# Order of the outer products in a two-level fast matrix product in split fp32

### What is the reference?

```python
def _L0_rec_ref(x, W_enc, b_enc, W_dec, b_dec):
    B, L, D, F = (1024, 2, 1024, 4096)
    f = jax.nn.relu(jnp.einsum('bld,ldf->bf', x, W_enc) + b_enc)
    x_hat = jnp.einsum('bf,lfd->bld', f, W_dec) + b_dec
    return x_hat          # x has 2048 rows (b), all in float32
```

### What was edited?

The outer products of each pass run as O1 O7 O2 O6 O4 O5 O3 in place of O1 O2 O6 O5 O4 O3 O7. S3 and T3 are made for the second one and kept in DRAM; S2 and T2 are made from them for the fourth. No sum is made in DRAM alone any more (S1 and R are gone; S1 is S2 + A11). In the encoder O7's part is spilled to DRAM and added onto two results by accumulating DMAs. The first block of each side is loaded in four pieces, and the first product runs piece by piece, behind 20 matmuls on zeros that start without data. The last block goes to one result only, its four stores on two queues. In the second product and at the start VectorE's order differs a little.

```diff
 PASSES = [("enc", 0), ("enc", 1), ("dec", 0), ("dec", 1)]
 
-O1, O2, O6, O5, O4, O3, O7 = range(7)
-OUTER = [("A11", "B11"), ("A12", "B21"), ("S2", "T2"), ("S1", "T1"), ("A22", "T4"), ("S4", "B22"), ("S3", "T3")]
-
+O1, O7, O2, O6, O4, O5, O3 = range(7)
+OUTER = [("A11", "B11"), ("S3", "T3"), ("A12", "B21"), ("S2", "T2"), ("A22", "T4"), ("S1", "T1"), ("S4", "B22")]
 
 RECIPES = {
-    "A11": ("A11", False, []), "A12": ("A12", False, []), "A22": ("A22", False, []), "S1": ("S1", False, []),
-    "S2": ("A11", True, ["S1"]), "S3": ("A21", True, ["A11"]), "S4": ("S2", True, ["A12"]),
+    "A11": ("A11", False, []), "A12": ("A12", False, []), "A22": ("A22", False, []),
+    "S3": ("A21", True, ["A11"]), "S2": ("S3", True, ["A22"]), "S1": ("S2", False, ["A11"]), "S4": ("S2", True, ["A12"]),
     "B11": ("B11", False, []), "B21": ("B21", False, []), "B22": ("B22", False, []),
-    "T1": ("B11", True, ["B12"]), "T2": ("B12", True, ["R"]), "T3": ("B12", True, ["B22"]), "T4": ("T2", True, ["B21"]),
+    "T3": ("B12", True, ["B22"]), "T2": ("T3", False, ["B11"]), "T4": ("T2", True, ["B21"]), "T1": ("B11", True, ["B12"]),
 }
 
 POSITIONS = 7
...
-def main_buffer(u):
-    return (u // len(OUTER)) % 2
+
+MAIN, OTHER = 0, 1
 
 
 def is_fresh(u):
...
 def target(u):
 
-    m = main_buffer(u)
     o = u % len(OUTER)
-    to = 1 - m if o in (O2, O5) else m
-    onto = 1 - m if o == O3 else m
-    return to, onto
-
-
-FINISH, STORE, ONTO, SPILL = range(4)
+    return MAIN if o in (O1, O6, O5) else OTHER, MAIN
+
+
+FINISH, STORE, ONTO, SPILL, FINISH_ONTO = range(5)
 
 
 def outputs_of(u):
 
     (kind, half), o = what(u)
-    m = main_buffer(u)
     if kind == "enc":
-        return {O2: [(FINISH, 1 - m, "11")], O4: [(SPILL, m, "21")], O3: [(FINISH, m, "12")],
-                O7: [(FINISH, 1 - m, "22"), (FINISH, m, "21")]}.get(o, [])
-    first = ONTO if half else FINISH
-    return {O2: [(first, 1 - m, "11")], O5: [(first, 1 - m, "22")], O4: [(first, m, "21")],
-            O3: [(ONTO if half else STORE, m, "12")], O7: [(ONTO, m, "22"), (ONTO, m, "21")]}.get(o, [])
+        return {O7: [(SPILL, OTHER, "22")], O2: [(FINISH, OTHER, "11")], O4: [(FINISH, OTHER, "21")],
+                O3: [(FINISH, MAIN, "22"), (FINISH, OTHER, "12")]}.get(o, [])
+    if half == 0:
+        return {O7: [(STORE, OTHER, "22"), (STORE, OTHER, "21")], O2: [(FINISH, OTHER, "11")], O4: [(FINISH_ONTO, OTHER, "21")],
+                O5: [(FINISH_ONTO, MAIN, "22")], O3: [(STORE, OTHER, "12")]}.get(o, [])
+    return {O7: [(ONTO, OTHER, "22"), (ONTO, OTHER, "21")], O2: [(ONTO, OTHER, "11")], O4: [(ONTO, OTHER, "21")],
+            O5: [(ONTO, MAIN, "22")], O3: [(ONTO, OTHER, "12")]}.get(o, [])
+
+
+def adds_spilled(u):
+
+    (kind, _), o = what(u)
+    return {O4: OTHER, O3: MAIN}.get(o) if kind == "enc" else None
 
 
 def recipe(u, side):
     (kind, half), o = what(u)
     name = OUTER[o][side]
-    if kind == "enc" and half == 1 and name in ("S2", "S3", "S4"):
+    if kind == "enc" and half == 1 and name[0] == "S":
         return name, (name, False, [])
     return name, RECIPES[name]
 
@@ -103,9 +108,9 @@
 def is_kept(u, side):
     (kind, half), o = what(u)
     name = OUTER[o][side]
-    if kind == "enc" and half == 0 and name in ("S2", "S3", "S4"):
-        return True
-    return name == "T2" or name == "S2" and kind == "dec"
+    if kind == "enc" and name[0] == "S":
+        return half == 0
+    return name in ("T3", "T2", "S3", "S2")
 
 
...
 
 OUTPUT_AT = output_steps()
-FINISH_ORDER = [job for step in sorted(OUTPUT_AT) for job in OUTPUT_AT[step] if job[1] == FINISH]
+FINISH_ORDER = [job for step in sorted(OUTPUT_AT) for job in OUTPUT_AT[step] if job[1] in (FINISH, FINISH_ONTO)]
 FINISHED = {(u, b, s): (i + 1) * NT for i, (u, how, b, c, s) in enumerate(FINISH_ORDER)}
 
-PRE_STEPS = {(0, 0): (1, 2), (1, 0): (2, 2), (1, 1): (7 * POSITIONS + 1, 1), (0, 2): (9 * POSITIONS, 3),
-             (1, 2): (9 * POSITIONS + 1, 3), (1, 3): (11 * POSITIONS, 3), (0, 3): (16 * POSITIONS, 3)}
-PRE_PASSES = [[0, 2, 3], [0, 1, 2, 3]]
-PRE_AT = {}
-for (side, p), (first, apart) in PRE_STEPS.items():
-    for i, b in enumerate(("11", "21" if side == 0 else "12", "12" if side == 0 else "22", "22" if side == 0 else "21")):
-        PRE_AT.setdefault(first + i * apart, []).append((p, side, b))
+SPILLED_AT = {}
+for u_ in range(OUTERS):
+    for s_ in SUBS:
+        if adds_spilled(u_) is not None:
+            at_ = u_ * POSITIONS + (LAST_PART[s_] if adds_spilled(u_) == OTHER else SUB_OF.index(s_)) + 2
+            SPILLED_AT.setdefault(at_, []).append((u_, s_))
 STEPS = PRODUCTS + 12
 
 
...
-        def pre_terms(p, side, b):
-
-            u = p * len(OUTER)
-            if side == 1:
-                return source(u, 1, "R", b), ["B11", "B22"]
-            return source(u, 0, "S1", b), ["A21", "A22"]
-
-        def tail(i):
-
-            side, name = ((0, "spare"), (1, "spare0"))[i]
-            return raw[side][:, SLOT[side][OUTERS - 1][name], :], outputs_of(OUTERS - 1)[i][2]
+        def tail():
+
+            return slot(0, OUTERS - 1, "spare"), result(OUTERS - 1, "12", LAST_BLOCK[1])
+
+        def store_tail(eng, i):
+
+            at, to = tail()
+            for n in range(i, NT, 2):
+                cols = slice(n * N, (n + 1) * N)
+                eng.wait_ge(tail_summed, n + 1)
+                eng.dma_start(to[:, cols], at[:, cols]).then_inc(tail_stored[i], 16)
 
         block = ctx.enter_context(nc.Block())
 
...
-            def copy_pre(p, side, b):
-                to, terms = pre_terms(p, side, b)
-                wait_source(sp, p * len(OUTER), side, terms[0], b)
-                sp.dma_start(to, source(p * len(OUTER), side, terms[0], b)).then_inc(pre_copied[side][b], 16)
-
-            sp.dma_start(a_raw[:, 0, :HALF], xT[0, 0, 0, 0, :, :HALF]).then_inc(first_half[0], 16)
-            sp.dma_start(a_raw[:, 0, HALF:], xT[0, 0, 0, 0, :, HALF:]).then_inc(loaded[0][0], 16)
+            for k in range(KT):
+                cols = slice(k * N, (k + 1) * N)
+                sp.dma_start(a_raw[:, 0, cols], xT[0, 0, 0, 0, :, cols]).then_inc(piece_loaded[0][k] if k < KT - 1 else loaded[0][0], 16)
             for side, b in ((0, "12"), (1, "21"), (0, "21"), (1, "12"), (1, "22"), (0, "22")):
...
-            def add_buffers(u, s):
-
-                m = main_buffer(u)
-                q = u * POSITIONS + LAST_PART[s]
-                wait_evac(pool, q, PAIRS - 1)
-                pool.dma_start(part(1 - m, s), part(m, s), accum_op=ALU.add).then_inc(added[1 - m][s], 16)
-
             def add_spilled(u, s):
-                m = main_buffer(u)
+
+                b = adds_spilled(u)
                 i, j = AT[s]
-                pool.wait_ge(added[1 - m][s], ADDED[u, 1 - m, s])
-                wait_stored(pool, m, s, STORED[of_outer(u, O4), m, s])
-                pool.dma_start(part(m, s), spilled[u // len(OUTER), i, j, :, :], accum_op=ALU.add).then_inc(added[m][s], 16)
+                wait_evac(pool, u * POSITIONS + (LAST_PART[s] if b == OTHER else SUB_OF.index(s)), PAIRS - 1)
+                wait_stored(pool, OTHER, s, STORED[of_outer(u, O7), OTHER, s])
+                pool.dma_start(part(b, s), spilled[u // len(OUTER), i, j, :, :], accum_op=ALU.add).then_inc(added[b][s], 16)
 
             def store_onto(u, how, b, c, s):
 
-                wait_complete(pool, u, b, s)
+                if how == FINISH_ONTO:
+                    pool.wait_ge(finished, FINISHED[u, b, s])
+                else:
+                    wait_complete(pool, u, b, s)
                 wait_stored(pool, UNDER[u, c, s][0], s, UNDER[u, c, s][1])
                 pool.dma_start(result(u, c, s), part(b, s), accum_op=ALU.add).then_inc(final_stored[b][s], 16)
-
-            def add_pre(p, side, b):
-                to, terms = pre_terms(p, side, b)
-                more = source(p * len(OUTER), side, terms[1], b)
-                wait_source(pool, p * len(OUTER), side, terms[1], b)
-                pool.wait_ge(pre_copied[side][b], 16 * (PRE_PASSES[side].index(p) + 1))
-                pool.dma_start(to, more, accum_op=ALU.add, max_dma_last_dim=4 * COLS).then_inc(pre_added[side][b], 16)
 
             for step in range(STEPS):
                 u, pos = divmod(step, POSITIONS)
                 v = u + 1
-                for p, side, b in PRE_AT.get(step - 2, []):
-                    add_pre(p, side, b)
-                q = step - 1
-                w, sub = q // POSITIONS, SUB_OF[q % POSITIONS]
-                if 0 <= q < PRODUCTS and LAST_PART[sub] == q % POSITIONS and what(w)[0][0] == "enc" and w % len(OUTER) == O7:
-                    add_buffers(w, sub)
                 if pos == 1:
                     add_term(v, 0, "11")
                     add_term(v, 1, "11")
...
+            def make_hi_first(c):
+
+                for h in range(KT // 2):
+                    k = c * (KT // 2) + h
+                    at, cols = slice(h * N, (h + 1) * N), slice(k * N, (k + 1) * N)
```

(149 more changed lines are left out.)

29 lines of the change are left out of this document (13 added, 16 removed).

### What does the profiler show before the change?

How to read it: one execution, slowest core, us unless ns; L and a number is a source line. 1 busy time by engine, 2 the same in 40 slices (tenths; PEclk the granted TensorE clock), 3 DMA queues, 4 the chain that set the end, 5 groups by cost and what they waited for, 6 DMA issues and landing times.

```text
span 2182.4 us, 23183 instructions
## 1 busy us (share of the span) xinstructions
PE 2139.5 (98%) x9408; PEld 1768.1 (81%) x9408; DVE 1778.9 (82%) x1344; ACT 1139.2 (52%) x1123; POOL 171.3 (8%) x214
## 2 busy tenths in 40 slices
PE   7997999999999999999999999999999999999998
PEld 6885888888888888888888878888888887888886
DVE  7786889888868978988778889889777878988985
ACT  4563454565656554345575645556544454444542
POOL 0010000110100010000000101000010010000110
PEclk9998999999999999999999999999999999999999
DMA  9999565998998999677795999878785599688886
GB/s 343 308 298 321 174 178 178 297 292 290 276 333 248 310 306 290 212 235 237 221 307 152 311 364 245 263 214 242 246 232 173 157 310 292 185 207 234 231 208 142
DMA packets 73578, 548.90 MB, mean 252 GB/s; under 512 B 8768, under 2 KB 8768, under 8 KB 10304
## 3 DMA queue, kind: packets, MB, share of 16 engines
q0 software_dynamic: 30240, 220.21, 46.2%
q1 hardware_dynamic: 42656, 326.13, 37.9%
q10 hardware_dynamic: 576, 1.07, 0.2%
HBM read 408.97 MB, written 188.74 MB: 274 GB/s over the span
## 4 chain that ended last, share of the span: by engine, by line
PE 88%; DMA 6%; DVE 4%; issue 1%; ACT 0%; SPq 0%; DVEq 0%; POOL 0%; POOLq 0%; ACTq 0%
PE ps L763 29%; PE ps L764 29%; PE ps L765 29%; DMA w_raw<-w_pre 2%; DMA a_raw<-xT 1%; DMA f_sum<-a_raw 1%; DVE w_lo L653 1%; DMA w_raw<-w_dec 1%; DMA w_raw<-w_enc 1%; DVE a_lo L645 1%; DVE quarter L722 1%; DVE a_raw L676 1%; DVE w_raw L690 1%; DVE a_raw L674 0%; ACT w_raw L616 0%
## 5 line engine op out<-in xcount | busy, mean ns | idle before, releaser
L763 PE MATMUL ps<-a_hi,w_hi 128*128 128x512 f32 x3136 | 1222.7, 390 | 32.7 <-DVE w_lo L653 28.9
L764 PE MATMUL ps<-a_lo,w_hi 128*128 128x512 f32 x3136 | 1221.5, 389 | 0.0
L765 PE MATMUL ps<-a_hi,w_lo 128*128 128x512 f32 x3136 | 1221.4, 389 | 0.0
L578 ACT ACTIVATE a_hi<-a_raw 128x1024 fp32r<-128x1024 f32 x392 | 414.8, 1058 | 699.8 <-PE ps L765 678.6
L645 DVE TENSOR_TENSOR a_lo<-a_raw,a_hi 128x1024 fp32r<-128x1024 f32 x392 | 478.6, 1221 | 317.1 <-ACT a_hi L578 317.0
L763 PEld LDWEIGHTS ps<-a_hi,w_hi 128*128 128x128 f32 x3136 | 589.7, 188 | 158.9 <-issue 36.6
L765 PEld LDWEIGHTS ps<-a_hi,w_lo 128*128 128x128 f32 x3136 | 589.6, 188 | 122.8
L764 PEld LDWEIGHTS ps<-a_lo,w_hi 128*128 128x128 f32 x3136 | 589.7, 188 | 122.1
L653 DVE TENSOR_TENSOR w_lo<-w_raw,w_hi 128x1024 fp32r<-128x1024 f32 x392 | 478.3, 1220 | 21.2 <-ACT w_hi L583 21.2
L583 ACT ACTIVATE w_hi<-w_raw 128x1024 fp32r<-128x1024 f32 x392 | 410.3, 1047 | 144.2 <-DVE w_raw L697 50.5
L722 DVE TENSOR_TENSOR quarter<-ps,quarter 128x1024 f32<-128x1024 f32 x328 | 389.4, 1219 | 35.2 <-PE ps L765 35.2
(11 more groups left out here) (26 smaller groups left out, 282.7 us busy)
## 6 DMA issues: line engine op xcount, KB each, us to landing
w_raw<-w_dec SPq DMA_DIRECT2D x48, 1024.0 KB, 13.7
w_raw<-w_enc SPq DMA_DIRECT2D x47, 1024.0 KB, 13.6
a_raw<-f_raw SPq DMA_DIRECT2D x40, 1024.0 KB, 8.6
f_raw<-quarter SPq DMA_DIRECT2D x32, 1024.0 KB, 13.1
a_raw<-xT SPq DMA_DIRECT2D x31, 1024.0 KB, 11.3
x_hat<-quarter POOLq DMA_DIRECT2D x30, 1024.0 KB, 14.4
a_raw<-x_sum SPq DMA_DIRECT2D x24, 1024.0 KB, 7.9
w_raw<-w_enc POOLq DMA_DIRECT2D x24, 1024.0 KB, 11.7
```

The costliest lines, as they stand in the source:

```text
L578: act.activation(a_hi[:, r, :], slot(0, u, A_OF[pos])[:, cols], ACT.Copy).then_inc(a_hi_made, 1)
L763: pe.matmul(bank, w_hi[:, r, w], a_hi[:, r, x], start=start, stop=False, skip_group_check=True)
L764: pe.matmul(bank, w_hi[:, r, w], a_lo[:, r, x], start=False, stop=False, skip_group_check=True)
L765: last = pe.matmul(bank, w_lo[:, r, w], a_hi[:, r, x], start=False, stop=stop, skip_group_check=True)
```

### What were the times without the change?

| what | value |
|---|---|
| time, median of 3 runs | 2182.62 us (2182.57 to 2184.52) |
| the profiled execution | 2184.25 us, its span 2182.4 us |
| PE busy | 2139.5 us (98%), 9408 matmuls |
| PE weight loads busy | 1768.1 us (81%) |
| DVE busy | 1778.9 us (82%) |
| ACT busy | 1139.2 us (52%) |
| POOL busy | 171.3 us (8%) |
| DMA, GpSimd's queue (q0) | 220.21 MB, 46.2% of 16 engines' span |
| DMA, the other queue (q1) | 326.13 MB, 37.9% |
| granted TensorE clock, mean | 0.994 |
| PE's share of the chain that ended last | 88% |

### What was predicted before the run?

TensorE was taken to set the time almost everywhere, at 0.23 us per matmul. Gains of 12 (middle, about 22 won and 10 back) + 1 (start) + 3.5 (end) = 16.5 us gave 2166 us, likeliest 2165, range 2153 to 2180.

### Did it help?

About level: a run takes 0.49% more time than it did.

The changed kernel takes 2194.62 us (median of 6 runs, 2193.81 to 2196.41) against 2183.21 us before (6 runs, 2182.57 to 2184.52). The ratio is 1.0049 with a 95% interval of 1.0038 to 1.0060: slower by half a per cent, where 2165 us was forecast. The profiled spans are 2192.4 us and 2182.4 us.

A forecast was written before the change was run, and what follows sets the result against it.

The forecast's parts named there:

- Without the sums in DRAM the long stall of the first pass goes.: Ahead of O6, first pass: 14.7 us without a matmul, and about 2 us of slow clock after it, were to go.
- O7 costs 3.2 us in each of three passes.: O7 in second place: a stall of 3.2 us in three passes, so about 10 us come back.
- O6 costs little, since T2 is built without a negation.: O6 in fourth place: needs loads, additions and mostly stores, but builds T2 without a negation; little cost expected, no figure given.
- The start gains about 1 us.: At the start: first matmul some 4 us sooner, but the third product waits for VectorE; about 1 us gained.
- The tail gains 3.5 us.: At the end: with four stores on two queues the last starts near 2173.5, not 2176.93; 3.5 us gained.
- The way to the other side that I had named: O6 and O7 stall by 6 us each in three passes: 36 us in place of 22, 2192 us; slower 0.10.

### Why was the prediction wrong?

The forecast was 2165 us, the result 2194.62 us against 2183.21 us before. The main cause: the change removed about 25 us of stalls ahead of O6 and made about 32 us of new ones, behind the ends of the first two passes (7.9 and 14.1 us) and ahead of O6 in the last pass (10.4 us). Two parts of the change make them. The result buffers no longer swap their roles from pass to pass, so that O1 waits for the last stores of the pass before: with the swap put back the kernel took 5.9 us less. And O7, which needs up to 16 block loads and additions and 8 stores of the sums, moved into second place, where its transfers meet the results of the pass before or stand ahead of the next burst: without its kept-sum stores in the third pass the kernel took a further 5.3 us less, without its accumulating stores in the last pass 8.3 us less. On top, an evacuation that nobody reads came to stand behind the last matmul (4.7 us). No run put O7 back into last place with the rest kept, so that its place is the root is argued from what its stores cost.

- "Without the sums in DRAM the long stall of the first pass goes." Right. The window from 175 to 200 us held 35 of 112 matmuls before (17.5 us lost, the slow clock behind the stall included) and holds all of them now, as do the windows from 225 to 275 us, where O6 now runs. The small stalls of O6 in the third pass (2.7 us) went too.

- "O7 costs 3.2 us in each of three passes." This is the step that failed, in place and in size. I priced O7 by a stall of O6 in the old order, about 10 us in three passes, and did not ask what else flows when O7 is prepared; the fixed buffer roles I put at nothing. The runs showed 32 us in their place. In the first pass O7 costs nothing but a little at the start. At the ends of the two encoder passes it meets eight result stores and four additions of the spilled part. There ScalarE's evacuation of O1 waited 12.5 and 11.6 us for a store of the same buffer, since O1 now writes the buffer whose last results are still on their way. With the buffers swapping roles each pass, as before the change, the time fell by 5.9 us to 2188.68 us: the stall of the first boundary was gone (112 matmuls from 600 to 625 us), and the second still lacked 52 matmuls from 1150 to 1200 us, now behind an addition to a block of T3. With eight stores of kept sums left out there too, it lacked 26 and the time was 2183.38 us. So the first boundary is a matter of buffer and order. The second is one of transfers for the half that those stores made; for the rest that is argued from the DMA share, which was 1.03 from 1150 to 1175 us with the buffers swapped.

- "O6 costs little, since T2 is built without a negation." Right in the third pass, wrong in the fourth, where 10.4 us are lost against 4.5 us before. The negation was not what mattered. Four additions to w_raw had a median flight of 30.0 us there, in a stretch with a DMA share of 1.02 and more, while six accumulating stores of results were issued in the same 100 us. With O7's eight accumulating stores left out of the last pass the flight was 19.6 us, 2.0 us were lost in the window and the time was 2186.29 us, 8.3 us less (one run).

- "The start gains about 1 us." It lost 2.7 us (17.9 against 15.2). I was right that the third product, not the first, sets the start; I missed that O7's negations stand there in ScalarE's order. By the trace VectorE waits 1.5 us behind one of them; no run shows what they cost in all. With the old start put back the time was 2194.56 us, unchanged, so the pieces and the early matmuls gained nothing.

- "The tail gains 3.5 us." It gained 1.1. The last outer product used to be one whose last block ScalarE evacuates, in a loop that ends before the last product; now VectorE evacuates it behind the last matmul, and the joining addition and the four of the tail come behind that. Without that evacuation the time fell by 4.7 us to 2189.90 us, and 3.5 us were left behind the last matmul where 10.2 us had been: a gain of 6.7 us, hidden behind needless work. It is more than forecast, since I counted only when the last store starts, and each of the last stores also lands sooner (2.3 to 2.4 us in that run against 5.1 to 7.1 us before).

- The way to the other side that I had named, O6 and O7 stalling for 36 us in all and 2192 us, was close in size to what came about (32 us of new stalls), but by luck: its stalls were to come at O7 and O6 in three passes, and they came behind two pass ends and at one O6. Slower deserved far more than the one chance in ten that I gave it: the DMA share of 1.02 was in the rows, and I had read it as the mark of a stall that would go, not of a limit that the new order would meet in other places.

Taken away together (swapped buffers, no S3 and T3 stores in the third pass, no O7 accumulating stores in the last, no last evacuation) these costs give 2170.38 us, which agrees with the sum of their single effects to 2 or 3 us. That is still 5 us above the forecast: about 15 us were lost in the middle of that run, 12 of them behind the end of the second pass, where the forecast had allowed 10 us in all. What share of it belongs to loads, additions or result stores was not separated.

The Trainium skill, "DMA: Bandwidth & Descriptors", section "Issuing engines are not separate DMA queues", says that transfers started from different engines end up on the same 16 DMA engines, and that spreading the issue saves only the sequencer's time. This case agrees: with the store that O1 waits for issued on ScalarE's queue the stall behind the first pass went, the one behind the second grew, and the time was 2193.66 us, 1.0 us less; and issuing that store took ScalarE's queue 0.34 us. What had held the store back for 10.6 us was not the issue but its place in SyncE's order, behind loads that waited on semaphores.

### What carries over to other kernels?

When a reordering brings two heavy preparations closer together, make the ledger of transfers for each slot (what is loaded, added and stored while this product runs, and what of the slot before is still in flight), and not the total: here the total fell by 3% and the time rose by 0.5%. Where a loop's last iteration changes its kind, look for work of the general path that now runs behind the last matmul. And when one wait is removed by an experiment, look in the same run for the next one at the same place before you book the gain.

### What did the runs show of the hardware?

- The flight of a decoder block of 1 MB added to w_raw by the GpSimd queue had a median of 16.6 us over the whole run and of 30.0 us between 1780 and 1880 us, where that queue took 74.0% of the 16 engines' time and the other 28.5%.
- A stall of TensorE was followed by the lower of its two clock levels: after 5.6 us of waiting the granted clock read 0.50 (1.2 GHz) from 38 to 42 us, where 11 matmuls ran in 4 us. With and without the matmuls on zeros the clock was 1.00 in the first 25 us.
- The last stores, four of 256 KB on two queues, took 2.3 to 2.6 us from issue to landing; before, the last four of eight on one queue took 5.1 to 7.1 us each. "Perfetto Trace Analysis" of the Trainium skill, section "Tensor Engine Instruction (MATMUL, LD_WEIGHTS)", calls VectorE and ScalarE strict first-in-first-out engines; the tail agrees, where four additions whose tiles were ready waited until 2186.83 us behind an evacuation that nobody needed and the joining addition.
